# A two-layer graph kernel: exponentials, alpha products and low parts in another order

## The diff under test

It reorders work on three engines. In the regular step ScalarE takes the exponentials of tiles 2 and 3 ahead of the roundings of tiles 0 and 1, VectorE takes the alpha products of tiles 0 and 1 between layer 0's sums and that of tile 2 right behind them, and GpSimd takes the low parts of alpha's tiles 0 and 1 ahead of the second power. In the start-up step (it = -1) ScalarE finishes the exponentials first and rounds only tile 3, GpSimd rounds tiles 0 to 2, and VectorE takes the alpha products earlier and the first y2_lo tiles later. The first step behind layer 0's end without a following graph has one low part of p ahead of one product.

```diff
@@ ScalarE, second_step
                 round_y1(at, 3)
-                round_alpha(at, 0)
-                xw_tile(at, 0)
                 leaky(at, 2)
                 exp_alpha(at, 2)
-                round_alpha(at, 1)
-                xw_tile(at, 1)
                 leaky(at, 3)
                 exp_alpha(at, 3)
+                xw_tile(at, 0)
+                wait(act, alpha_hi_ready, at.tile(2, 2))
+                round_alpha(at, 3)
+                xw_tile(at, 1)
                 xw_tile(at, 2)
                 xw_tile(at, 3)
@@ ScalarE, regular step
                         leaky(at, 1)
                         exp_alpha(at, 1)
-                        round_alpha(at, 0)
                         leaky(at, 2)
                         exp_alpha(at, 2)
-                        round_alpha(at, 1)
+                        round_alpha(at, 0)
                         leaky(at, 3)
                         exp_alpha(at, 3)
+                        round_alpha(at, 1)
@@ VectorE
-            def layer0_end(at, fill=None):
+            def layer0_end(at):
                 h_sum(at, 0)
                 residual0(at, 0)
-                if fill is not None:
-                    fill()
+                if at.live(2):
+                    p_split(at, 3)
                 h_sum(at, 1)
                 stat0(at, 0)
                 residual0(at, 1)
                 mean_var0(at, 0)
+                if at.live(2):
+                    a_mul(at, 0)
                 h_sum(at, 2)
                 stat0(at, 1)
                 residual0(at, 2)
                 mean_var0(at, 1)
+                if at.live(2):
+                    a_mul(at, 1)
                 h_sum(at, 3)
@@ VectorE, second_step
                 y1_split(at, 2)
+                a_mul(at, 1)
                 y1_split(at, 3)
-                a_mul(at, 1)
-                y2_lo_tile(at, 0)
                 a_mul(at, 2)
-                y2_lo_tile(at, 1)
                 h_sum(at, 0)
                 residual0(at, 0)
+                a_mul(at, 3)
                 h_sum(at, 1)
                 stat0(at, 0)
                 residual0(at, 1)
                 mean_var0(at, 0)
-                a_mul(at, 3)
+                y2_lo_tile(at, 0)
                 stat0(at, 1)
+                y2_lo_tile(at, 1)
                 h_sum(at, 2)
@@ VectorE, regular_step
                 p_first_half(at)
-                layer0_end(at, lambda: p_split(at, 3))
-                a_mul(at, 0)
+                layer0_end(at)
+                a_mul(at, 2)
                 norm0(at, 0)
                 norm0(at, 1)
-                a_mul(at, 1)
+                a_mul(at, 3)
                 norm0(at, 2)
                 norm0(at, 3)
-                a_mul(at, 2)
-                a_mul(at, 3)
                 for t in range(T):
                     y2_lo_tile(at, t)
@@ VectorE, the step without a following graph
+                    p_split(at, 0)
                     p_mul(at, 1)
-                    p_split(at, 0)
@@ GpSimd, alpha_split
-                if t >= ACT_ROUNDED:
+                if t != T - 1 if at.is_step(-1) else t >= ACT_ROUNDED:
@@ GpSimd, step
                     layer0_scale(at, 0)
                     if at.live(2):
                         alpha_split(at, 0)
+                        alpha_split(at, 1)
                     layer0_scale(at, 1)
                     if at.live(2):
-                        for t in range(1, T):
-                            alpha_split(at, t)
+                        alpha_split(at, 2)
+                        alpha_split(at, 3)
```

## What the kernel has to compute

```python
# layer 0
Xw = X @ Wv + bv
e = leaky_relu((Xw @ aw[:d])[:, None, :] + (Xw @ aw[d:])[:, :, None] + ab, 0.2)
alpha = A * exp(e)
transition = alpha / (sum(alpha, -1) + 1e-12)
H = X @ Wk[0] + bk[0] + (transition @ X) @ Wk[1] + bk[1] + (transition @ transition @ X) @ Wk[2] + bk[2]
x1 = layernorm(X + relu(H))
# layer 1
weight = A * exp((x1 @ Wq.T + bq) @ (x1 @ Wk.T + bk).T)
out = layernorm(x1 + (weight / sum(weight, 2)) @ (x1 @ Wv.T + bv))
```

## Baseline

| | before |
|---|---|
| time, median of 3 runs | 640.56 us |
| the profiled execution's own time | 640.56 us |
| span of the profile | 638.5 us |
| PE busy | 615.2 us, 96% |
| DVE (VectorE) busy | 525.8 us, 82% |
| ACT (ScalarE) busy | 333.8 us, 52% |
| POOL (GpSimd) busy | 298.1 us, 47% |
| mean granted clock of TensorE | 0.998 of full speed |

### Its profile

One profiled execution on the slowest core, in us unless ns is written; L12 is line 12 of the kernel. 1 busy time (PEld: TensorE's weight loads), 2 busy tenths in 40 slices (PEclk: granted clock), 3 DMA queues, 4 the chain that ended last, 5 costly groups with the idle time before them and its releaser, 6 DMA issues.

```text
span 638.5 us, 12330 instructions
## 1 busy us (share of the span) xinstructions
PE 615.2 (96%) x4196; PEld 568.7 (89%) x4196; DVE 525.8 (82%) x1390; ACT 333.8 (52%) x681; POOL 298.1 (47%) x423
## 2 busy tenths in 40 slices
PE   8989999999999999999999999999999999999995
PEld 7977999999989989999999989989999899989994
DVE  5787897888978888898888988888798888978776
ACT  4544736465463735736466454645736466454444
POOL 0663280734718255280744718256280644708122
PEclk9999999999999999999999999999999999999999
DMA  8610404114050220504114050220504103030001
GB/s 274 237 34 4 147 1 148 34 47 137 1 182 2 98 85 1 182 2 148 36 40 142 2 182 2 81 102 3 181 2 145 38 30 121 2 116 1 34 1 66
DMA packets 21871, 49.31 MB, mean 77 GB/s; under 512 B 2863, under 2 KB 4914, under 8 KB 21810
## 3 DMA queue, kind: packets, MB, share of 16 engines
q1 hardware_dynamic: 21116, 47.75, 22.4%
q10 hardware_dynamic: 694, 0.79, 0.4%
HBM read 40.11 MB, written 8.42 MB: 76 GB/s over the span
## 4 chain that ended last, share of the span: by engine, by line
PE 52%; DVE 16%; POOL 15%; issue 12%; ACT 2%; DMA 1%; POOLq 0%; DVEq 0%
PE bank L341 15%; PE bank L355 14%; POOL alpha_lo L1229 9%; PE bank L460 4%; PE bank L456 4%; PE bank L455 4%; DVE stats L903 4%; POOL alpha_hi L1148 3%; DVE x L917 3%; DVE h L890 2%; PE bank L404 2%; PE bank L401 2%; PE bank L400 2%; PE bank L384 2%; POOL rstd L1170 2%
## 5 line engine op out<-in xcount | busy, mean ns | idle before, releaser
L355 PE MATMUL bank<-y_hi,alpha_hi 128*128 128x256 f32 (+1 forms) x512 | 146.8, 287 | 10.8 <-POOL alpha_lo L1229 9.0
L355 PE MATMUL bank<-y_hi,alpha_lo 128*128 128x256 f32 (+1 forms) x512 | 144.7, 283 | 0.0
L355 PE MATMUL bank<-y_lo,alpha_hi 128*128 128x256 f32 x512 | 144.1, 281 | 0.0
L1167 POOL TENSOR_SCALAR var<-mv 128x2 f32<-128x2 f32 x64 | 13.8, 216 | 247.0 <-DVE mv L909 218.0
L355 PEld LDWEIGHTS bank<-y_hi,alpha_hi 128*128 128x128 f32 x512 | 97.3, 190 | 14.3 <-issue 11.2
L629 ACT ACTIVATE y_hi<-y 128x256 fp32r<-128x256 f32 x64 | 26.8, 418 | 144.3 <-DVE y L869 144.3
L1229 POOL TENSOR_TENSOR alpha_lo<-alpha,alpha_hi 128x512 fp32r<-128x512 f32 x60 | 82.9, 1381 | 34.3 <-ACT alpha_hi L667 31.8
L355 PEld LDWEIGHTS bank<-y_hi,alpha_lo 128*128 128x128 f32 x512 | 97.2, 190 | 0.6
L355 PEld LDWEIGHTS bank<-y_lo,alpha_hi 128*128 128x128 f32 x512 | 97.4, 190 | 0.0
L341 PE MATMUL bank<-w_hi,xt_lo 128*128 128x258 f32 (+1 forms) x232 | 78.2, 337 | 0.0
L341 PE MATMUL bank<-w_lo,xt_hi 128*128 128x258 f32 (+1 forms) x232 | 78.1, 337 | 0.0
(11 more groups left out here) (130 smaller groups left out, 1666.7 us busy)
## 6 DMA issues: line engine op xcount, KB each, us to landing
adj_sb<-in_adj_t_dram SPq DMA_DIRECT2D x64, 256.0 KB, 3.3
x_sb<-in_x_dram SPq DMA_DIRECT2D x16, 512.0 KB, 3.3
out_dram<-shared SPq DMA_DIRECT2D x15, 512.0 KB, 4.2
xt<-in_x_t_dram SPq DMA_DIRECT2D x14, 512.0 KB, 5.3
si_row<-si_line SPq DMA_DIRECT2D x15, 256.0 KB, 3.5
xt<-in_x_t_dram SPq DMA_DIRECT2D x4, 256.0 KB, 5.5
shared<-in_w_all_dram ACTq DMA_DIRECT2D x2, 256.0 KB, 4.6
out_dram<-shared SPq DMA_DIRECT2D x2, 256.0 KB, 2.0
```

The lines of the kernel that those rows point to most:

```text
L355: last = pe.matmul(dst[:, 0:y.shape[-1]], a[:, j, nodes(t)], y[:, j, :], start=(j == 0 and n == 0), stop=(j == T - 1 and n == 2))
```

## Expected

The prediction took TensorE to bound the regular step, standing still only for alpha_lo. 8.5 us from 14 regular steps and 1.1 us from the start-up step sum to 9.6 us off: 631.0 us, range 629.5 to 633.5.

## On the chip

Run time went down by 1.5%.

The changed kernel takes 630.99 us (median of 4 runs, 630.6 to 631.3) against 640.58 us before: a ratio of 0.985 with a 95% interval from 0.9833 to 0.9867, or 9.59 us off. The profiled execution took 630.6 us, with a span of 628.6 us.

What follows compares the result with a forecast made beforehand.

Steps and rivals of the forecast that it cites:

- mechanism for the gain: Regular step: two alpha products between layer 0's sums end the fourth low part near 273.3, some 3 us earlier.
- What the wait costs: Regular step: TensorE's whole 0.61 us wait for alpha_lo of tile 3 goes; 14 steps give 8.5 us.
- Nothing takes it back: Regular step: no other TensorE wait stands there, and sums delayed 1.4 us still come early enough, so 0.61 us stays gained.
- The start-up step: Start-up step: earlier exponentials and products remove about a microsecond of VectorE's idling; put at 1.1 us gained.
- The slower way: Layer 0's sums: a product waits for its loading adjacency tile, delaying x1 and y2_lo; 0.4 us per step, 646 us; slower 0.03.

## Looking back

### Why the prediction hit the time with the wrong terms

The main cause of the gain is that VectorE takes alpha's first two products between layer 0's sums. This ended TensorE's wait for the fourth tile of alpha_lo (alpha's low part) in every regular step. With VectorE's products alone in their new place the kernel took 627.7 us instead of 639.96; with them alone taken back and the rest of the change kept it took 646.44 us, against 630.99 with the whole change. The forecast was 631.0 us. Its mechanism for the gain was right, but three of its terms were wrong and cancelled: that the time came out so close is luck.

**What the wait costs: mis-sized.** The forecast took the 0.61 us of idle time that the trace gives ahead of the matmul, 8.5 us for 14 steps. With the products' new place alone, where the wait went and nothing new came, the step shortened by 0.84 us (38.42 to 37.58 us), which is 11.8 us for 14 steps. The kernel before shows why, by the starts of the matmuls around the wait, whose own start is 276.42:

```profile
275.42 0.28 PE L355 MATMUL bank<-y_hi,alpha_lo 128*128 128x258 f32 x1
275.54 0.28 PE L355 MATMUL bank<-y_lo,alpha_hi 128*128 128x256 f32 x1
...
276.62 0.29 PE L355 MATMUL bank<-y_hi,alpha_lo 128*128 128x258 f32 x1
276.74 0.28 PE L355 MATMUL bank<-y_lo,alpha_hi 128*128 128x256 f32 x1
```

Matmuls start 0.12 us apart when nothing waits. Here 0.88 us lie between 275.54 and 276.42 and 0.20 us to the next, so 0.76 and 0.08 us are lost: 0.84. The listed idle time is short because it counts from the end of a matmul that is drawn 0.28 us long while the next one could start after 0.12. With the whole change the fourth low part ends 1.35 us ahead of the matmul that waited for it (270.81 against 272.16); the forecast had it about 2.4 us ahead.

**"Nothing takes it back": this step failed.** The forecast let VectorE's later sums come 1.4 us late, since x1 and y2_lo would still come well before TensorE reads them. It did not follow VectorE on to its next deadline, x1t_lo (the low part of the turned x1) of the step after. VectorE was busy 82% of the span before and has little room. With GpSimd taking two low parts of alpha ahead of layer 0's second power, the norms on VectorE that use that power come later, and so does all that follows on VectorE's list. TensorE's weight loads then wait for x1t_lo in the regular steps, 0.3 us each on average, which PE's own list of waits does not show. Moving that one low part back behind the power alone, with the rest of the change kept, took 627.47 us instead of 630.99, the period went from 37.76 to 37.58 us, and these waits were gone. The forecast named GpSimd's new order as part of what brings alpha_lo early. It wasn't needed: with either order TensorE does not wait for alpha_lo in a regular step, and what the order decided here is when the power lets VectorE go on.

**The start-up step: mis-sized, and in sign.** The forecast expected 1.1 us from idle time of VectorE that goes away there. With the start-up step alone in its new order the kernel took 640.49 us against 640.42, and with it alone left in the old order 630.33 us, the same as the whole change within the intervals. From VectorE's first sum of y1 to TensorE's wait for x1t_lo the stretch takes 25.55 us after and 25.15 us before. VectorE's idle times there did go (0.85 us for an exponential and 0.37 us for a rounding), and TensorE's wait of 1.78 us for y2_lo shrank to 0.56. But the forecast counted the products at their old length: the last three took 2.02 us before (0.68, 0.69, 0.65) and take 3.98 us after (1.79, 1.10, 1.09). They ran into GpSimd, which starts its three roundings and its low parts at the same time. VectorE and GpSimd in the start-up step after:

```profile
32.27 1.79 DVE L879 TENSOR_TENSOR alpha<-alpha,adj_sb 128x512 f32<-128x512 f32 x1
...
32.14 1.38 POOL L1231 TENSOR_TENSOR alpha_lo<-alpha,alpha_hi 128x512 fp32r<-128x512 f32 x1
```

This product of tile 1 took 0.68 us in the same step before. Now it stands ahead of the last low part of y1, for which TensorE waits 0.38 us that it did not wait before, and it ends 0.54 us behind GpSimd's instruction (34.06 against 33.52). That this contention is what costs the 0.4 us was read from the traces and not tried by itself.

**The sum.** Forecast: 8.5 and 1.1, together 9.6 us. In the traces: 9.2 us gained from the start-up step's end to the last instruction, of which 7.3 are eleven periods of 0.67 us (0.84 freed, 0.18 given back), and 0.4 us lost in the start-up step. The profiled execution also came 1.09 us sooner to VectorE's first sum of y1, where no code changed: 0.34 us by an earlier start of TensorE's first products and the rest by their closer starts. The code up to that sum is the same in every kernel of this document, and among their seven traces it lies anywhere from 26.02 to 27.11; this is the chance of one execution and no gain of the change.

The forecast had no term for one move, the low part of p that goes ahead of a product in a step near the end. TensorE's wait for p_lo there, 0.5 us, is gone, and between the last two turns of x1 that is worth 0.6 us where x1t_lo is not late (21.32 us before, 20.71 with the one low part of alpha moved back on GpSimd). With the whole change the late x1t_lo takes it back (21.31 us). That move was not tried by itself.

**The slower way** that the forecast named, products among the sums that wait for adjacency tiles still loading, did not happen: both took 0.66 us there, at 258.80 and 260.52, at once behind the instruction before them.

### What to carry to other kernels

Price a wait of TensorE by the distance of its matmuls' starts against the usual one, and ask the weight loads for waits too: a busy PE and a short list of waits can still hide a fraction of a microsecond in each step. When an engine that works off the critical path is near full, follow each delay along its own list to its next deadline, into the following step, before calling it free. Take a change of several moves apart: here one of them brought more than the whole, and another gave part of it back.

### What the runs showed of the hardware

VectorE's norms and products on SBUF operands grow when GpSimd's low parts and roundings run beside them. A pair of norms took 0.73 us in the kernel before, while GpSimd stood idle, and takes 1.70 us beside two low parts; a product of 512 columns took 0.68 us alone and 1.79 us where GpSimd's low part had begun 0.13 us before it. With the whole change VectorE is busy 22.7 us longer (525.8 to 548.5 us), most of it in these norms (37.6 to 58.1 us); with the products' move alone it is 2.0 us longer (527.8 us). The Trainium skill, SBUF — State Buffer, section "Who interferes with whom", says that the two engines share a pair of ports as an exclusive lock, and that a VectorE instruction with two inputs in SBUF contends with a GpSimd instruction that reads SBUF. The trace agrees in the start-up step's three long products (1.79, 1.10 and 1.09 us): each ends 0.53 to 0.54 us behind the end of the GpSimd instruction that had begun ahead of it (34.06, 35.42 and 37.87 against 33.52, 34.89 and 37.34), a little less than the 0.68 us that a product takes alone.

It can go the other way. In a regular step of the kernel after, alpha's product of tile 3 starts 0.02 us behind GpSimd's power (265.48 against 265.46) and keeps its 0.68 us, while the power takes 1.27 us instead of the 0.71 us that the first power takes.
